# Rows of q and k by SBUF-to-SBUF copies from dims-first projections

### Which function is being tuned?

```python
xn = _layernorm(x, axis=-1)                                # x: 16 x 256 x 256
# attention
qkv = xn @ qkv_w.T + qkv_b                                 # 3 x 16 heads x 16 dims
q, k = q * emb, k * emb                                    # emb: 256 tokens x 16 dims
scores = where(causal, q @ k.T / sqrt(16), -inf)
att = softmax(scores) @ v @ out_w.T + out_b
# feed-forward; W = LUT[4-bit code] * scale of its block of 32, hidden size 2048
inter = gelu(xn @ Wgate.T) * (xn @ Wup.T)
out = x + att + inter @ Wdown.T
```

### Which lines change?

The weights of q and k are rearranged as they are split, so that a projected piece `f` holds 16 dims of 8 heads with the dims outermost (partition = dim * 8 + head); the two groups of eight heads become the even and the odd heads, and the columns of v, the rows of out_w and the bias are taken in that order. A row copy then goes from 128 partitions of `qk16` straight to 16 partitions of `qs` or `ks`. The stack, its stores and its loads are gone; there are again twelve copies for each sequence. The bias is turned in DRAM (`ws_bias`) and read back in four pieces. The scales of all slices are read from `sc16` in SBUF, eight partitions repeated 16 times each; the spreading product is gone. The low halves of x 2 and 3 go from GpSimd to VectorE, that of the first q from VectorE to GpSimd, that of the first k the other way. The order of DMAs, of VectorE's work and of GpSimd's late work (`wo` low half, residual add) changes as shown.

```diff
+
+            return w.rearrange("p a (j e) -> p a e j", e=2 * D)
+
+        def dims_first(w):
+            return w.rearrange("p a (e j) -> p a e j", e=2 * D)
...
+                rows = P // 16 * SLICES
+                src = sc16[s:rows:SLICES].rearrange("a p n -> a (p n)").unsqueeze(1).broadcast_to([P // 16, 16, 2 * SW])
                 sp.dma_start(scale[:, s % SCALE_SLOTS, :, :].rearrange("p s n -> p (s n)"), src)\
                     .then_inc(scale_in[s % SCALE_SLOTS], 16)
...
-            def store_stack(b, part):
-
-                sp.dma_start(stack[b, part].rearrange("p f t -> p (f t)"),
-                             qk16[:, b, part, :, :].rearrange("p f t -> p (f t)")).then_inc(stack_out[b][part], 16)
-
-            def load_rows(b, part):
-
-                for y in range(2):
-                    for copy, x in ((0, 1), (1, 0), (2, 0), (2, 1)) if part == 0 else ((0, 0), (1, 1)):
-                        s0 = stack[b, part, 0, 2 * x + y]
-                        src = bass.AP(s0.tensor, s0.offset, [[4 * T, D], [4 * T * D, H // 2], [1, T]])
-                        rows = slice(y * SIDE + copy * D, y * SIDE + (copy + 1) * D)
-                        sp.dma_start((qs, ks)[x][rows, b, :, :], src).then_inc(stack_in[b], 16)
-
-            def load_stack(b, part):
-
-                sp.wait_ge(stack_out[b][part], 16)
-                if (b, part) == (0, 0):
-                    sp.wait_ge(ks_filled, 2)
-                load_rows(b, part)
+            def copy_rows(engine, b, part, x, ys=(0, 1)):
+
+                for y in ys:
+                    for copy in ((1, 2), (0, 2))[x] if part == 0 else (x,):
+                        r0 = y * SIDE + copy * D
+                        engine.dma_start((qs, ks)[x][r0:r0 + D, b, :, :], qk16[:, b, part, 2 * x + y, :])\
+                            .then_inc(rows_in[b], 16)
...
             sp.dma_start(idh[:, :], id_f16).then_inc(idh_in, 16)
+            load_w(0, wqk_loaded[0])
             load_x(1)
-            for third in range(2):
-                cols = slice(third * C, (third + 1) * C)
-                sp.dma_start(wqkv_in[:, :, cols], qkv_wT[:, :, cols]).then_inc(wqk_loaded[third], 16)
+            load_w(1, wqk_loaded[1])
             load_codes(0)
-            sp.dma_start(qb[:, :], qkv_b).then_inc(qb_in, 16)
-            sp.dma_start(emb_sb[:, :], emb).then_inc(emb_in, 16)
-            sp.dma_start(wqkv_in[:, :, 2 * C:3 * C], qkv_wT[:, :, 2 * C:3 * C]).then_inc(wv_loaded, 16)
+            e0 = emb[0]
+            sp.dma_start(emb_sb[:, :], bass.AP(e0.tensor, e0.offset, [[T, D], [0, P // D], [1, T]])).then_inc(emb_in, 16)
+            load_w(2, wv_loaded)
             load_codes(1)
+            sp.wait_ge(bias_out, 16)
+            for f in range(4):
+
+                b0 = ws_bias[f // 2 * 2, f % 2 * D:f % 2 * D + 1]
+                src = bass.AP(b0.tensor, b0.offset, [[1, D], [2 * D, H // 2]])
+                sp.dma_start(qb[:, f:f + 1], src, allow_slow_non_contiguous=True).then_inc(qb_in, 16)
             sp.wait_ge(scale_split, 4)
-            for twin in range(2):
-                sp.dma_start(ws_scales[:, twin].rearrange("a s p n -> a s (p n)"),
-                             sc16[:, :, :].rearrange("r p n -> r (p n)")).then_inc(scales_out, 16)
+            load_scales(0)
+            load_scales(1)
             load_codes(2)
-            sp.dma_start(vb[:, :], v_b.partition_broadcast(P)).then_inc(const_in, 16)
-            sp.dma_start(mask_sb[:, :], masks[:, P:]).then_inc(const_in, 16)
-            sp.wait_ge(scales_out, 2 * 16)
...
+            sp.dma_start(vb[:, :], v_b.partition_broadcast(P)).then_inc(vb_in, 16)
+            sp.dma_start(mask_q_sb, masks[:, P:2 * P]).then_inc(mask_q_in, 16)
+            sp.wait_ge(qk_high[0], 1)
+            copy_rows(sp, 0, 0, 0)
+            sp.wait_ge(qk_high[0], 2)
+            sp.wait_ge(ks_filled, 2)
+            copy_rows(sp, 0, 0, 1)
+            sp.wait_ge(q_low, 1)
+            copy_rows(sp, 0, 1, 0)
+            sp.wait_ge(k_low, 1)
+            copy_rows(sp, 0, 1, 1)
             load_scales(2)
             load_codes(3)
             load_scales(3)
-            sp.wait_ge(qk_high, 1)
-            store_stack(0, 0)
-            sp.wait_ge(qk_low[0], 2)
-            store_stack(0, 1)
-            load_stack(0, 0)
-            load_stack(0, 1)
+            sp.dma_start(mask_k_sb, masks[:, 2 * P:]).then_inc(mask_k_in, 16)
+            sp.wait_ge(qk_high[1], 1)
+            copy_rows(sp, 1, 0, 0)
+            copy_rows(sp, 1, 0, 1)
+            sp.wait_ge(qk_low, 1)
+            copy_rows(sp, 1, 1, 0)
+            copy_rows(sp, 1, 1, 1)
             load_codes(4)
             load_scales(4)
             load_codes(5)
-            sp.wait_ge(qk_high, 2)
-            store_stack(1, 0)
-            sp.wait_ge(qk_low[1], 1)
-            store_stack(1, 1)
             load_scales(5)
-            load_stack(1, 0)
-            load_stack(1, 1)
             load_codes(6)
...
-            sp.dma_start(wo_in[:, :, :], out_wT).then_inc(wo_loaded, 16)
+            for y in range(2):
+                for half in range(2):
+                    w0 = out_wT[y * D, half]
+                    src = bass.AP(w0.tensor, w0.offset, [[2 * D * 2 * C, H // 4], [2 * C, D], [1, C]])
+                    sp.dma_start(wo_in[half * SIDE:(half + 1) * SIDE, y, :], src).then_inc(wo_loaded, 16)
...
-            pool.wait_ge(idh_in, 16)
-            for s in range(SPREAD):
-                rows = P // 16 * SLICES
-                nc.gpsimd.tensor_copy(pick[0:rows, s, :].rearrange("p (a k) -> p a k", k=16),
-                                      idh[0:rows, s:rows:SLICES].unsqueeze(2).broadcast_to([rows, P // 16, 16]))\
-                    .then_inc(pick_ready, 1)
+            low_of_x(1)
             split_scales()
-            low_of_x(1)
             rstd_of_x(1)
-            pool.wait_ge(qb_in, 16)
+            pool.wait_ge(qb_in, 4 * 16)
             nc.gpsimd.tensor_scalar(qbs[:, :], qb[:, :], WSA, None, ALU.mult).then_inc(qb_scaled, 1)
-            low_of_x(2)
-            low_of_x(3)
-            low_of_first_k()
...
                     low_of_inter(n - 1)
-                if n == 13:
-
-                    pool.wait_ge(wo_high, 1)
-                    nc.gpsimd.tensor_tensor(wo[:, :, 1, :], wo_in[:, :, :], wo[:, :, 0, :], ALU.subtract).then_inc(wo_low, 1)
-                if n == 11:
-
-                    pool.wait_ge(ob_in, 16)
-                    for tt in range(SUB):
-                        pool.wait_ge(x_low[tt], 1)
-                    nc.gpsimd.tensor_tensor(xs[:, :, :], xs[:, :, :], ob[:, :].unsqueeze(1).broadcast_to([P, SUB, C]),
-                                            ALU.add).then_inc(xres_ready, 1)
             low_of_inter(NTILES - 1)
+            pool.wait_ge(wo_high, 1)
+            nc.gpsimd.tensor_tensor(wo[:, :, 1, :], wo_in[:, :, :], wo[:, :, 0, :], ALU.subtract).then_inc(wo_low, 1)
+            pool.wait_ge(ob_in, 16)
+            for tt in range(SUB):
+                pool.wait_ge(x_low[tt], 1)
+            nc.gpsimd.tensor_tensor(xs[:, :, :], xs[:, :, :], ob[:, :].unsqueeze(1).broadcast_to([P, SUB, C]),
+                                    ALU.add).then_inc(xres_ready, 1)
...
-                nc.scalar.activation(wqkv[:, :, 0, cols], wqkv_in[:, :, cols], ACT.Copy, scale=WSA).then_inc(high, 1)
+                if third < 2:
+                    nc.scalar.activation(dims_first(wqkv[:, :, 0, cols]), heads_first(wqkv_in[:, :, cols]), ACT.Copy,
+                                         scale=WSA).then_inc(high, 1)
+                else:
...
+            def high_of_first_qk(pair):
+                act.wait_ge(rope_done[0], pair + 1)
+                halves = slice(2 * pair, 2 * pair + 2)
+                nc.scalar.activation(qk16[:, 0, 0, halves, :], qk[:, 0, halves, :], ACT.Copy).then_inc(qk_high[0], 1)
...
-            keep_scale(0)
             act.wait_ge(wv_loaded, 16)
             high_of_wqkv(2, wv_high)
-            keep_scale(1)
             keep_xT(2, 0)
             keep_xT(2, 1)
-            high_of_qk(0)
-            act.wait_ge(const_in, 2 * 16)
+            high_of_first_qk(0)
+            high_of_first_qk(1)
...
+                if third == 2:
+                    nc.vector.scalar_tensor_tensor(out=wqkv[:, :, 1, cols], in0=wqkv_in[:, :, cols], scalar=WSA,
+                                                   in1=wqkv[:, :, 0, cols], op0=ALU.mult, op1=ALU.subtract).then_inc(low, 1)
+                    return
+                for a in range(2):
+                    last = nc.vector.scalar_tensor_tensor(
+                        out=dims_first(wqkv[:, :, 1, cols])[:, a], in0=heads_first(wqkv_in[:, :, cols])[:, a], scalar=WSA,
+                        in1=dims_first(wqkv[:, :, 0, cols])[:, a], op0=ALU.mult, op1=ALU.subtract)
+                last.then_inc(low, 1)
...
-            stats_of_x(1)
             high_of_x(0)
             all_of_x(0)
             high_of_x(1)
+            all_of_x(1)
```

(156 more changed lines are left out.)

### What does the profiler show before the change?

The page is one execution under the profiler, slowest core; times in us unless marked ns, Lnnn a source line. Parts: engine busy times, 40 slices in busy tenths (PEclk is TensorE's granted clock), DMA queues, the critical chain, the costliest instruction groups (busy, mean ns, idle before and its releaser), DMA issues.

```text
span 118.6 us, 2281 instructions; the slowest of 8 cores (116.4 to 118.6 us)
## 1 busy us (share of the span) xinstructions
PE 106.1 (89%) x858; PEld 60.4 (51%) x858; DVE 93.5 (79%) x182; ACT 51.3 (43%) x93; POOL 39.7 (33%) x40
## 2 busy tenths in 40 slices
PE   6955979995839999999999979997999999999991
PEld 2312968542224344444444334365555566989980
DVE  5339999999999999999999999999799842204042
ACT  5508934521621223333432334598549862331310
POOL 7754705430732333332239618243000000402200
PEclk9999999999999999999999999999999999999999
DMA  2779827655689355999316920000000000000022
GB/s 75 177 204 329 231 55 168 97 189 137 112 140 336 96 133 149 146 209 169 107 26 135 314 67 0 0 6 3 6 0 6 0 0 0 6 0 0 6 83 94
DMA packets 10691, 11.88 MB, mean 100 GB/s; under 512 B 1368, under 2 KB 6936, under 8 KB 10680
## 3 DMA queue, kind: packets, MB, share of 16 engines
q1 hardware_dynamic: 10680, 11.74, 40.1%
HBM read 9.73 MB, written 1.97 MB: 99 GB/s over the span
## 4 chain that ended last, share of the span: by engine, by line
PE 60%; DVE 14%; DMA 13%; SPq 5%; issue 3%; ACT 2%; DVEq 0%
PE bank L795 26%; PE bank L986 16%; DMA stack<-qk_space 5%; DMA xs<-in_x 5%; DVE bits L605 4%; SPq L289 4%; PE bank L935 4%; DMA ks<-stack 4%; PE bank L884 4%; PE bank L876 3%; PE bank L915 3%; DVE x_space L578 3%; PE bank L956 2%; DVE w_space L596 2%; PE bank L940 1%
## 5 line engine op out<-in xcount | busy, mean ns | idle before, releaser
L795 PE MATMUL bank<-xT,W 128*128 128x512 f16 x192 | 43.9, 379 | 1.3 <-DVE inter L679 1.3
L392 POOL TENSOR_TENSOR W<-inter,W 128x512 f16<-128x512 f32 x16 | 20.1, 1253 | 33.0 <-ACT W L468 33.0
L795 PEld LDWEIGHTS bank<-xT,W 128*128 128x128 f16 x192 | 18.6, 98 | 22.3 <-DVE inter L679 1.8
L986 PE MATMUL bank<-W 128*128 128x256 f16 x192 | 24.7, 273 | 0.0
L463 ACT ACTIVATE gel<-bank 128x512 f32<-128x512 f32 x16 | 9.5, 596 | 28.4 <-PE bank L795 28.4
L986 PEld LDWEIGHTS bank<-W 128*128 128x128 f16 x192 | 17.6, 98 | 4.2 <-issue 1.9
L660 DVE TENSOR_REDUCE mx<-bank 128x2 f32<-128x512 f32 (+1 forms) x24 | 15.4, 684 | 0.0
L486 ACT ACTIVATE qk_space<-bank 128x512 f32<-128x512 f32 x24 | 13.1, 595 | 4.5 <-DVE bank L687 4.5
L468 ACT ACTIVATE W<-inter 128x512 f16<-128x512 f32 x16 | 10.0, 623 | 7.2 <-DVE inter L679 7.2
L605 DVE TENSOR_SCALAR bits<-code 128x512 int32<-128x512 int32 x24 | 12.7, 572 | 0.0
L687 DVE TENSOR_TENSOR bank<-bank,mask_sb 128x256 f32<-128x256 f32 (+1 forms) x24 | 11.1, 513 | 1.8 <-PE bank L915 1.7
(11 more groups left out here) (73 smaller groups left out, 108.2 us busy)
## 6 DMA issues: line engine op xcount, KB each, us to landing
code<-in_codes SPq DMA_DIRECT2D x12, 256.0 KB, 6.1
scale<-ws_scales SPq DMA_DIRECT2D x10, 256.0 KB, 5.9
stack<-qk_space SPq DMA_DIRECT2D x4, 256.0 KB, 6.2
w_space<-in_qkv_wT SPq DMA_DIRECT2D x3, 256.0 KB, 6.3
ks<-stack SPq DMA_DIRECT2D x12, 64.0 KB, 2.5
qs<-stack SPq DMA_DIRECT2D x12, 64.0 KB, 2.5
xs<-in_x SPq DMA_DIRECT2D x2, 256.0 KB, 4.3
out<-res SPq DMA_DIRECT2D x4, 128.0 KB, 1.7
```

The costliest lines, as they stand in the source:

```text
L392: nc.gpsimd.tensor_tensor(inter16(n, 1), inter32(n), inter16(n, 0), ALU.subtract).then_inc(inter_low, 1)
L795: last = mm(dst, lhs(a, pl), rhs(a, pr), start=start and n == 0, stop=stop and n == len(terms) - 1, skip_group_check=True)
L986: last = mm(out_sums(s4, tail), inter16(n, pl)[:, s4 // 2, (s4 % 2) * P:(s4 % 2 + 1) * P], W[:, par, pr, cols], start=n == 0 and s4 % 2 == ...
```

### How fast was the old version?

| | before |
|---|---|
| time, median of 2 runs | 119.89 us (119.51 to 120.27) |
| profiled execution: its own time | 120.75 us |
| profiled execution: span of its slowest core | 118.6 us |
| spans of the 8 cores | 116.4 to 118.6 us |
| granted TensorE clock, mean of a core | 0.971 to 1.000 |
| TensorE (PE) busy | 106.1 us, 89% |
| VectorE (DVE) busy | 93.5 us, 79% |
| ScalarE (ACT) busy | 51.3 us, 43% |
| GpSimd (POOL) busy | 39.7 us, 33% |
| DMA moved | 11.88 MB in 10691 packets |
| issue to landing, median: store of the stack | 6.2 us for 256 KB |
| issue to landing, median: one row load | 2.5 us for 64 KB |
| issue to landing, median: scales of a slice | 5.9 us for 256 KB |

### What happened to the run time?

New time over old: 1.262, so slower.

| | before | after |
|---|---|---|
| time, median | 120.36 us (10 runs) | 151.63 us (11 runs, 149.76 to 155.77) |
| ratio to before | | 1.262, 95% interval 1.256 to 1.268 |
| span of the slowest core | 118.6 us | 148.8 us |
| granted TensorE clock, mean of a core | 0.971 to 1.000 | 0.883 to 0.896 |
| busy: TensorE, VectorE | 106.1, 93.5 us | 111.9, 93.3 us |

Some executions of either kernel are a few per cent longer at a lower granted clock; the medians hold them too, the ratio is that of the others alone. The change makes the kernel 26% slower, by about 31 us. VectorE is busy as long as before. TensorE is busy 5.8 us longer for as many matmuls (854, before 858), because part of them run at a lower granted clock; the rest is idle time. The page after shows where: 40 slices of 3.7 us, busy tenths, granted clock, DMA share and what was moved.

The account below looks back on a forecast made before the run. The prediction took TensorE to carry the chain of waits through nearly all of the kernel, VectorE close behind. Its terms, 2.4 - 0.5 + 1.0 + 0.4 = 3.3 us off 119.9, gave 116.6 us, range 114.2 to 119.6.

Parts of the forecast that it names:

- estimate of the start: Kernel start: scale products leave TensorE, two low halves of 0.42 us each join VectorE's chain; net 0.4 us gained.
- the strongest way to the other side: Bias transfers in 4-byte pieces delay rope or first gate 5 us: 122 us; slower by over 2% had chance 0.12.
- The wait for the rows of q and k: Step from projection to scores: TensorE's 2.4 us wait for the last row load goes, as store and return are dropped.
- VectorE's fullness: Step from projection to scores: VectorE is nearly full there and may give back some 0.5 us of the 2.4 gained.
- The 1.0 us late in the gate and up tiles: TensorE's wait after shifts slowed beside GpSimd's residual add; moving the add behind the last low half gains 1.0 us.
- the 3.3 us that were forecast: Whole kernel: the summed gain, 2.4 - 0.5 + 1.0 + 0.4 us, off 119.9 us.

### Why was the prediction wrong?

Forecast were 116.6 us (114.2 to 119.6) and faster; measured were 151.63 us.

**The cause: the turned copy of the bias at the start.** The change turns the bias of q and k by a copy from DRAM to DRAM, 2 KB in 4-byte pieces. That copy alone, added to the kernel before, took it from 120.09 to 145.35 us; the change without it took 125.48 us instead of 151.63. 512 writes of 4 bytes from SBUF to DRAM took the kernel before to 140.12 us (two executions, 137.92 and 142.31), while the same 2 KB copied from DRAM to DRAM in its own order left it at 120.60 us. So it is neither the bytes nor the path from DRAM to DRAM, but the 4-byte pieces, and they hold up the other queue's transfers: the identity matrix, which TensorE needs for its first transposes, landed 28.1 us after its issue, before 3.5 us, and TensorE stood 22.2 us for it. That it takes writes to DRAM is likely: four loads of the bias in 4-byte pieces into SBUF landed in 5.3 to 5.8 us and did no such harm. But they went through the other queue and 5.6 us later, so they are no exact counterpart. "DMA: Bandwidth & Descriptors" of the Trainium skill says under "Rules for kernel authors" that a last dim that is not contiguous becomes one descriptor per element; the profile agrees, with 516 packets against 32 for the straight copy. The same page names, under "Specifications", 512 B as the smallest transfer at line rate and a read-modify-write below it; size alone does not tell the cases apart here, since the pieces that went into SBUF were as small and landed in under 6 us.

**The step of the prediction that failed** is its estimate of the start, a gain of 0.4 us. It named the right suspect, as the strongest way to the other side: the bias goes through two transfers of 4-byte pieces and the first scales stand behind them, with 5 us of delay and 122 us. It took the copy for one slow transfer that delays those who wait for it, the bias and position factors on q and k and the first gate tile. The copy held up the weights, x of the second sequence and the identity as well, which do not wait for it: the first transposes started at 29.86 us, without the copy at 6.53 us, so 23 us instead of 5. No row of the kernel before had a 4-byte write to DRAM to price it by.

**The rest of the start** was missed too, by less. Without the bias copy the first gate tile began at 21.79 us, 0.44 us later than before, where 0.4 us of gain were counted. The weights of q and k, read heads first, took ScalarE 1.08 us a piece (0.63 before) and VectorE 1.08 us (0.68 before), TensorE waited 1.8 us for them, and from 10 to 22 us its granted clock was 0.86 of full speed (before 1.00). "SBUF — State Buffer" of the Trainium skill states, under "Door 1: the DMA port swizzle", lines of 16 bytes in SBUF and a penalty for each access that goes to a new line. ScalarE's reads 128 bytes apart at 1.7 times the time (1.08 / 0.63) fit that, but no run here took them alone.

**The wait for the rows of q and k**, 2.4 us before the first scores, was forecast to go with the store to DRAM and the loads from it, less 0.5 us for VectorE. The wait itself went: without the bias copy the first scores began at 31.50 us (forecast: 32), 2.95 us earlier than before. But all of it was given back at the next tile, in a 2.45 us wait for the row maxima and twelve products that took 4.44 instead of 2.75 us. That came from what the prediction did not follow: the change also moved codes and scales behind the row copies in the one queue. The row copies were issued one every 0.64 us (forecast and before: 0.47), the codes and scales of the next slices stood behind 12 and 24 of them, and VectorE waited 1.4 us for scales 2 and 3.6 us for codes 4. Putting the codes and scales of slices 4 and 5 ahead of the second sequence's copies brought 125.48 to 121.68 us; putting scales 2, codes 3 and scales 3 ahead of the first sequence's brought 118.22 us, and there the trace shows the whole step: the wait went from 2.45 to 0.67 us and the twelve products from 4.44 to 2.75 us, 3.5 us together, as much as the time fell (121.68 - 118.22). What VectorE's fullness costs is then at most the 0.67 us, near the 0.5 us that were forecast.

**The size of that term** was read on one core. The 2.4 us stand in the kernel before on its slowest core, 6, alone. TensorE's wait for these rows on cores 4, 5 and 2:

```profile
PE bank L876 <- DMA ks<-stack: 1.2, 1, 1.2
...
PE bank L876 <- DMA ks<-stack: 1.0, 1, 1.0
...
PE bank L876 <- DMA ks<-stack: 0.4, 1, 0.4
```

The other four cores do not wait for the rows at all. So with it gone most cores gain little, and one of them becomes the slowest. In the comparison that measured 118.22 us the span of the middle core fell by 0.8 us (116.8 to 116.0), that of the slowest by 1.2 us (117.9 to 116.7).

**The 1.0 us late in the gate and up tiles** went as forecast: GpSimd's residual add moved behind the last low half, and no wait there remained in the traces of the kernels without the bias copy; before, all eight cores had it. The pair of VectorE shifts that took 3.63 us beside that add takes 0.75 us undisturbed, not the 1.2 us that the prediction names. No run moved the add alone.

**Main cause and sizes, outright.** Of the 31 us about 26 are the turned copy of the bias in 4-byte writes to DRAM, the other 5 are the order of the queue, 7.3 us (125.48 to 118.22), less the 1.8 us that the rest gains. With the bias handed in turned and the queue's order mended, the rest of the change is worth 1.8 us of the 3.3 us that were forecast: 118.22 against 120.03 us, ratio 0.987 (0.982 to 0.992). That is clear of the noise but under 2%, and it is the sum of all the rest, the row copies, the moved residual add and the slower start among it, which no run takes apart. Open is why so few writes take so long, about 36 ns each if 512 are divided into the 18.5 us in which they landed, while 16 engines are there to share them: whether it is their falling into the same 2 KB, eight cores doing it at once, or the size between 4 bytes and the larger pieces of the straight copy, was not tried.

### What carries over to other kernels?

Price a transfer by its pieces and by where they are written, not by its bytes, and ask what else is in flight beside it: a tiny turned copy to DRAM can stop the queue that carries everything else. Where a layout must be turned, hand it in turned; turning it in SBUF was not tried here. Look at a wait on every core before it is counted as gain: one that only the slowest core has is worth no more than its lead over the next. And when a round trip leaves the one issuing queue, walk the queue once more from top to bottom: what stood in front of it, and what now stands behind its replacement?

### What did the runs show of the hardware?

- 512 writes of 4 bytes to DRAM from one queue, with 0.2% (from SBUF) to 1.4% (the turned copy after the change) of the engines' time in the profile's queue table, held a 32 KB load of another queue for 18.1 to 28.1 us (3.5 us before). The queue's own share of time does not show what it costs; the landing times and the low GB/s beside a high DMA share do (after the change 35 GB/s at 91% from 4 to 28 us). "DMA: Bandwidth & Descriptors" of the Trainium skill says, under "Back-pressure in remote DMA", of transfers between cores, that stalled writes also stall the other queues of the engine; the landing times fit that, here with plain writes to DRAM. That writes were stalled is not shown.
- A wait of TensorE can cost twice. With the bias handed in turned, twelve products took 4.44 us each time behind waits of 2.45 and 1.81 us, while the granted clock of that stretch was 0.76; after the change they took 5.28 us behind one of 3.12 us. With the queue's order mended they took 2.75 us behind one of 0.67 us. It does not follow each wait: they took 2.75 us behind one of 2.40 us in the kernel before, and behind one of 2.45 us after the change.
- Row copies were issued one every 0.64 us from SBUF and one every 0.47 us from DRAM, at the same 64 KB.
